# Layer 2's plain group mixed: two chunks stay fp32, two come in two parts

## The edit

Layer 2's group 2 is of the new kind "mixed": its first two chunks stay fp32, its last two come in two parts, the rounded copy by ScalarE and the subtraction by GpSimd. The product is one VectorE instruction into the same slot as before; the slot is free when TensorE and GpSimd have both read their chunks. Layer 3's group 2 stays plain. Weights are staged in a new chunk order (whole chunks last), with one DMA for the split ones and one for the whole ones per layer, and a new number of split chunks in layer 2 (14 instead of 12). `pool_ready` and `plain_ready` become one semaphore.

```diff
-SPLIT = (0, 1, 3)
-NS = len(SPLIT)
-PLAIN = 2
+MIXED = 2
+PARTS = {1: 2, 2: 0}
...
-    return ("vector", "pool", "plain", "pool")[q]
+    return ("vector", "pool", "mixed" if PARTS[layer] else "plain", "pool")[q]
+
+def parts(i, layer, q):
+    k = kind(i, layer, q)
+    return slice(G, G) if k == "plain" else slice(G - PARTS[layer], G) if k == "mixed" else slice(0, G)
...
-POOL_NO, VECTOR_NO, PLAIN_NO = numbered("pool"), numbered("vector"), numbered("plain")
-SPLIT_NO, SLOT_NO = numbered("pool", "vector"), numbered("pool", "plain")
+POOL_NO, VECTOR_NO, PLAIN_NO = numbered("pool", "mixed"), numbered("vector"), numbered("plain", "mixed")
+SPLIT_NO, SLOT_NO = numbered("pool", "vector", "mixed"), numbered("pool", "plain", "mixed")
...
-                for n, q in enumerate(SPLIT):
-                    sp.dma_start(WS[:, w, n, :, :], wd[:, G * q:G * q + G, :]).then_inc(ws_loaded[w], 16)
-                sp.dma_start(WF[:, w, :, :], wd[:, G * PLAIN:G * PLAIN + G, :]).then_inc(wf_loaded[w], 16)
+                n = NP[w + 1]
+                sp.dma_start(WS[w + 1], wd[:, 0:n, :]).then_inc(ws_loaded[w], 16)
+                sp.dma_start(WF[w + 1][:, :, :], wd[:, n:G * Q, :]).then_inc(wf_loaded[w], 16)
...
-                    if kind(*before) == "plain":
+                    if kind(*before) != "pool":
                         dve.wait_ge(plain_used, PLAIN_NO[before] + 1)
-                    else:
+                    if kind(*before) != "plain":
                         dve.wait_ge(low_by_pool, POOL_NO[before] + 1)
...
-                nc.gpsimd.tensor_tensor(ZL[:, n % LSLOTS, :, :], ZS[:, m % PSLOTS, :, :], ZH[:, n % HSLOTS, :, :],
+                c = parts(*g)
+                nc.gpsimd.tensor_tensor(ZL[:, n % LSLOTS, c, :], ZS[:, m % PSLOTS, c, :], ZH[:, n % HSLOTS, c, :],
                                         ALU.subtract).then_inc(low_by_pool, 1)
...
-                nc.scalar.activation(ZH[:, n % HSLOTS, :, :], src, ACT.Copy).then_inc(high_ready, 1)
+                nc.scalar.activation(ZH[:, n % HSLOTS, c, :], src, ACT.Copy).then_inc(high_ready, 1)
...
                 if live(i - 3):
                     relu(i - 3, 2)
+                if live(i - 1):
+                    high(i, 1, 2)
                 if live(i - 2):
                     copy_operand(i, 2, 1)
...
-                if q == PLAIN:
-                    plain(g, acc, WF[:, layer - 1, :, :], False)
-                else:
-                    k = SPLIT.index(q)
-                    wh, wl = WH[:, layer - 1, k, :, :], WL[:, layer - 1, k, :, :]
+                if kind(*g) in ("plain", "mixed"):
+                    plain(g, acc, WF[layer], range(parts(*g).start), False)
+                if kind(*g) != "plain":
+                    k = ORDER[layer].index(G * q + parts(*g).start)
+                    wh, wl = WH[layer][:, k:k + G, :], WL[layer][:, k:k + G, :]
                     split_high(g, acc, wh, wl, q == 0)
                     split_low(g, acc, wh, q == Q - 1)
```

More of the change, by code:

```diff
@@ L46, in kind, with chunk_order @@
         return "plain" if i < HEADS else "pool"
-    return ("vector", "pool", "plain", "pool")[q]
+    return ("vector", "pool", "mixed" if PARTS[layer] else "plain", "pool")[q]
+def parts(i, layer, q):
+    k = kind(i, layer, q)
+    return slice(G, G) if k == "plain" else slice(G - PARTS[layer], G) if k == "mixed" else slice(0, G)
+def chunk_order(layer):
+    whole = [G * MIXED + c for c in range(G - PARTS[layer])]
+    return [c for c in range(G * Q) if c not in whole] + whole
+ORDER = {layer: chunk_order(layer) for layer in (1, 2)}
+NP = {layer: G * (Q - 1) + PARTS[layer] for layer in (1, 2)}
 GROUPS = [(i, layer, q) for i in range(TILES + 2) for layer in range(3) if live(i - layer)
@@ L85, in cin_kernel @@
         W1H, W1L = sb("W1H", [128, G, OUT], f32r), sb("W1L", [128, G, OUT], f32r)
-        WF = sb("WF", [128, 2, G, OUT])
-        WH = sb("WH", [128, 2, NS, G, OUT], f32r)
-        WL = sb("WL", [128, 2, NS, G, OUT], f32r)
+        WF = {n: sb(f"WF{n}", [128, G * Q - NP[n], OUT]) for n in (1, 2)}
+        WH = {n: sb(f"WH{n}", [128, NP[n], OUT], f32r) for n in (1, 2)}
+        WL = {n: sb(f"WL{n}", [128, NP[n], OUT], f32r) for n in (1, 2)}
         bias_sb = sb("bias_sb", [128, 3])
@@ L105, in cin_kernel @@
         W1T = X[:, 2, 1, :].rearrange("p (g o) -> p g o", g=G)
-        WS = X[:, 3, :, :].rearrange("p (w n) (g o) -> p w n g o", w=2, g=G)
+        staged = X[:, 3, :, :].rearrange("p j (g o) -> p (j g) o", g=G)
+        WS = {1: staged[:, 0:NP[1], :], 2: staged[:, NP[1]:NP[1] + NP[2], :]}
         OUTS = X[:, 0, 0:2, :].rearrange("p a (b c) -> p (a b) c", b=2)
@@ L127, in cin_kernel @@
         narrow_ready, narrow_used = sem("narrow_ready"), sem("narrow_used")
-        plain_ready, plain_used = sem("plain_ready"), sem("plain_used")
-        pool_ready, vector_ready = sem("pool_ready"), sem("vector_ready")
+        product_ready, vector_ready = sem("product_ready"), sem("vector_ready")
+        plain_used = sem("plain_used")
         high_ready, high_used = sem("high_ready"), sem("high_used")
@@ L140, in wait_low @@
         def wait_low(engine, g):
-            if kind(*g) == "pool":
+            if kind(*g) == "vector":
+                engine.wait_ge(low_by_dve, VECTOR_NO[g] + 1)
+            else:
                 engine.wait_ge(low_by_pool, POOL_NO[g] + 1)
-            else:
-                engine.wait_ge(low_by_dve, VECTOR_NO[g] + 1)
         def wait_relu(engine, i, layer):
@@ L204, in _ @@
                     if t >= XSLOTS:
-                        sp.wait_ge(pool_ready, POOL_NO[t - XSLOTS + 2, 2, Q - 1] + 1)
+                        sp.wait_ge(product_ready, SLOT_NO[t - XSLOTS + 2, 2, Q - 1] + 1)
                     load_x(t)
@@ L236, in low_weights @@
                 dve.wait_ge(w_high, w + 1)
-                nc.vector.tensor_tensor(WL[:, w, :, :, :], WS[:, w, 0:NS, :, :], WH[:, w, :, :, :],
-                                        ALU.subtract).then_inc(w_low, 1)
+                nc.vector.tensor_tensor(WL[w + 1][:, :, :], WS[w + 1], WH[w + 1][:, :, :], ALU.subtract).then_inc(w_low, 1)
             def product(i, layer, q):
@@ L259, in product @@
                     before = SLOTTED[m - PSLOTS]
-                    if kind(*before) == "plain":
+                    if kind(*before) != "pool":
                         dve.wait_ge(plain_used, PLAIN_NO[before] + 1)
-                    else:
+                    if kind(*before) != "plain":
                         dve.wait_ge(low_by_pool, POOL_NO[before] + 1)
-                done = plain_ready if kind(*g) == "plain" else pool_ready
-                nc.vector.tensor_tensor(ZS[:, m % PSLOTS, :, :], h, x, ALU.mult).then_inc(done, 1)
+                nc.vector.tensor_tensor(ZS[:, m % PSLOTS, :, :], h, x, ALU.mult).then_inc(product_ready, 1)
             def narrow(i):
@@ L366, in wait_use @@
                 else:
-                    act.wait_ge(pool_ready, POOL_NO[i, layer, 2 * lay + 1] + 1)
+                    act.wait_ge(product_ready, SLOT_NO[i, layer, 2 * lay + 1] + 1)
             def copy_operand(i, layer, lay):
@@ L391, in high @@
                     wait_low(act, SPLITS[n - HSLOTS])
-                if kind(*g) == "pool":
-                    act.wait_ge(pool_ready, POOL_NO[g] + 1)
-                    src = ZS[:, SLOT_NO[g] % PSLOTS, :, :]
-                else:
-                    act.wait_ge(vector_ready, VECTOR_NO[g] + 1)
-                    src = ZP[:, :, :]
-                nc.scalar.activation(ZH[:, n % HSLOTS, :, :], src, ACT.Copy).then_inc(high_ready, 1)
+                c = parts(*g)
+                if kind(*g) == "vector":
+                    act.wait_ge(vector_ready, VECTOR_NO[g] + 1)
+                    src = ZP[:, c, :]
+                else:
+                    act.wait_ge(product_ready, SLOT_NO[g] + 1)
+                    src = ZS[:, SLOT_NO[g] % PSLOTS, c, :]
+                nc.scalar.activation(ZH[:, n % HSLOTS, c, :], src, ACT.Copy).then_inc(high_ready, 1)
             def relu(t, layer):
@@ L426, in high_weights @@
             def high_weights(w):
-                act.wait_ge(ws_loaded[w], 16 * NS)
-                nc.scalar.activation(WH[:, w, :, :, :], WS[:, w, 0:NS, :, :], ACT.Copy).then_inc(w_high, 1)
+                act.wait_ge(ws_loaded[w], 16)
+                nc.scalar.activation(WH[w + 1][:, :, :], WS[w + 1], ACT.Copy).then_inc(w_high, 1)
             copy_operand(0, 0, 0)
@@ L464, in _ @@
                 if live(i - 2):
+                    high(i, 2, 2)
                     high(i, 2, 3)
@@ L477, in wait_bank, with plain @@
                 return ACC[n % BANKS][:, :]
-            def plain(g, acc, w, first):
-                pe.wait_ge(plain_ready, PLAIN_NO[g] + 1)
+            def plain(g, acc, w, chunks, first):
+                pe.wait_ge(product_ready, SLOT_NO[g] + 1)
                 m = SLOT_NO[g]
-                for c in range(G):
```

(26 more changed lines are left out.)

## The computation

```python
for i in range(n):
    H = h.shape[1]                                   # 32, 64, 64
    Wk = Ws[i].reshape(Ws[i].shape[0], H, M)         # 128 x H x 32
    xk = relu(einsum('bhd,bmd,ohm->bod', h, x0, Wk) + bs[i][None, :, None])
    if i != n - 1:
        half = xk.shape[1] // 2
        outs.append(xk[:, :half]); h = xk[:, half:]
    else:
        outs.append(xk)
return concatenate([o.sum(axis=-1) for o in outs], axis=1)
```

## Baseline

| | |
|---|---|
| time, median of 3 (lowest to highest) | 1797.07 us (1795.3 to 1797.59) |
| the profiled execution | 1795.95 us, span 1794.2 us |
| granted TensorE clock, mean | 0.993 |
| VectorE, GpSimd, ScalarE busy | 93%, 82%, 68% |

### Profiler output for the unedited kernel

The page is one execution under the profiler, slowest core; times in us unless marked ns, Lnnn a source line. Parts: engine busy times, 40 slices in busy tenths (PEclk is TensorE's granted clock), DMA queues, the critical chain, the costliest instruction groups (busy, mean ns, idle before and its releaser), DMA issues.

```text
span 1794.2 us, 18303 instructions
## 1 busy us (share of the span) xinstructions
PE 1763.8 (98%) x6532; PEld 1233.3 (69%) x6532; DVE 1675.3 (93%) x915; ACT 1216.6 (68%) x1090; POOL 1463.1 (82%) x322
## 2 busy tenths in 40 slices
PE   5999999999999999999999999999999999999998
PEld 3667767776776677677677767766776776777675
DVE  5999999999999999999999999999999999999995
ACT  3676776677667767767766776677677677667763
POOL 2788888888888888888888888888888888888885
PEclk8999999999999999999999999999999999999999
DMA  6333333323324323333333233243233332332310
GB/s 237 133 116 104 133 95 125 132 87 134 132 80 138 126 88 132 115 106 132 93 128 132 86 135 131 80 138 126 90 132 111 109 132 91 130 133 85 135 27 21
DMA packets 54171, 205.82 MB, mean 115 GB/s; under 512 B 10688, under 2 KB 11584, under 8 KB 45632
## 3 DMA queue, kind: packets, MB, share of 16 engines
q1 hardware_dynamic: 54080, 204.65, 34.3%
HBM read 153.75 MB, written 0.52 MB: 86 GB/s over the span
## 4 chain that ended last, share of the span: by engine, by line
PE 98%; DMA 1%; DVE 0%; ACT 0%; SPq 0%; issue 0%; ACTq 0%; DVEq 0%
PE ACC L483 25%; PE ACC L490 23%; PE ACC L492 23%; PE ACC L499 23%; PE ACC L505 3%; DMA X<-in_xrows 1%; DVE ZS L265 0%; ACT ZH L398 0%; DVE ZL L281 0%; ACT HP L382 0%; SPq L165 0%; ACT R L410 0%; ACT H L415 0%; DVE S L295 0%; ACT R L419 0%
## 5 line engine op out<-in xcount | busy, mean ns | idle before, releaser
L356 POOL TENSOR_TENSOR ZL<-ZS,ZH 128x2048 fp32r<-128x2048 f32 x318 | 1462.9, 4619 | 322.7 <-ACT ZH L398 320.6
L265 DVE TENSOR_TENSOR ZS<-HP,X 128x2048 f32<-128x2048 f32 x448 | 1011.5, 2281 | 93.2 <-PE ACC L483 76.7
L398 ACT ACTIVATE ZH<-ZS 128x2048 fp32r<-128x2048 f32 x318 | 606.0, 1906 | 21.7 <-DVE ZS L265 20.1
L490 PE MATMUL ACC<-ZH,WL 128*128 128x512 f32 x1536 | 474.6, 431 | 10.1 <-ACT ZH L398 10.1
L382 ACT ACTIVATE HP<-H 128x512 f32<-128x512 f32 x256 | 153.9, 601 | 475.1 <-DVE ZS L265 465.9
L483 PE MATMUL ACC<-ZS,WF 128*128 128x512 f32 x1024 | 460.2, 592 | 0.0
L499 PE MATMUL ACC<-ZL,WH 128*128 128x512 f32 x1536 | 421.2, 396 | 3.1 <-DVE ZL L281 3.1
L492 PE MATMUL ACC<-ZH,WH 128*128 128x512 f32 x1536 | 422.4, 397 | 0.0
L490 PEld LDWEIGHTS ACC<-ZH,WL 128*128 128x128 f32 x1536 | 290.3, 189 | 131.2 <-issue 71.5
L499 PEld LDWEIGHTS ACC<-ZL,WH 128*128 128x128 f32 x1536 | 288.4, 188 | 74.5 <-DVE ZL L281 4.0
L492 PEld LDWEIGHTS ACC<-ZH,WH 128*128 128x128 f32 x1536 | 289.7, 189 | 70.7
(11 more groups left out here) (31 smaller groups left out, 384.7 us busy)
## 6 DMA issues: line engine op xcount, KB each, us to landing
X<-in_xrows SPq DMA_DIRECT2D x62, 2048.0 KB, 7.6
H<-H SPq DMA_DIRECT2D x256, 128.0 KB, 2.3
XD<-in_xdup SPq DMA_DIRECT2D x64, 256.0 KB, 2.9
H<-H SPq DMA_DIRECT2D x256, 64.0 KB, 2.0
X<-in_xrows SPq DMA_DIRECT2D x4, 1024.0 KB, 8.2
X<-in_w SPq DMA_DIRECT2D x7, 256.0 KB, 10.0
WF<-in_w SPq DMA_DIRECT2D x2, 256.0 KB, 11.6
out<-X SPq DMA_DIRECT2D x3, 128.0 KB, 1.8
```

What stands on the lines that cost most here:

```text
L265: nc.vector.tensor_tensor(ZS[:, m % PSLOTS, :, :], h, x, ALU.mult).then_inc(done, 1)
L356: nc.gpsimd.tensor_tensor(ZL[:, n % LSLOTS, :, :], ZS[:, m % PSLOTS, :, :], ZH[:, n % HSLOTS, :, :], ALU.subtract).then_inc(low_by_pool, 1)
L398: nc.scalar.activation(ZH[:, n % HSLOTS, :, :], src, ACT.Copy).then_inc(high_ready, 1)
L490: nc.tensor.matmul(acc, wl[:, c, :], ZH[:, n % HSLOTS, c, :], start=(first and c == 0), stop=False)
```

## Expected

The prediction took TensorE to bound the kernel: 0.32 us less per tile, times 64 tiles, is 20 us less, with the other engines' added work not holding it up. It expected 1777 us, between 1773 and 1789.

## Measured

New time over old: 0.9883, so faster.

The changed kernel takes 1776.17 us (median of 4 runs, 1776.07 to 1776.48) against 1797.33 us before; the ratio is 0.9883, 95% interval [0.9869, 0.9897]. The profiled execution has 1776.09 us, a span of 1774.3 us (19.9 less than before) and a mean granted TensorE clock of 0.992 of 2.4 GHz.

A forecast was written before the change was run, and what follows sets the result against it.

The forecast's parts named there:

- The price per tile: TensorE, layer 2: a chunk takes 0.86 us as fp32, 0.70 split; two chunks save 0.32 us per tile, 20 us over 64.
- TensorE bounds: Whole kernel: TensorE is busy 1763.8 us of a 1794.2 us span, and 98% of the last chain is its own work.
- No price for going from one form to the other inside a group: TensorE's stream: the passage between forms is inside the measured times and occurs as often as before.
- GpSimd has room for a half subtraction: GpSimd per tile: 2.3 us more work, 1.97 us wait filled, rest pushed 0.3 us; load 22.9 to 25.2 of 27.7 us.
- VectorE can follow: VectorE gets nothing new and waits 1.26 us per tile for a layer 3 slot, so it can run 0.32 us faster.
- The way to slower: GpSimd, over 90% loaded, falls behind; TensorE waits for low parts some 0.6 us per tile: 1815 us; slower had chance 0.09.

## Review

### Why the prediction was right

**The main cause: TensorE does each of the two changed chunks faster as three split matmuls than as one fp32 matmul, which it runs in two passes, in all 64 tiles, and TensorE's stream had no gaps.** The prediction gave 0.86 us for an fp32 chunk and 0.70 for a split one, 0.32 us per tile and 20 us in all: 1777 us. Measured: the tile fell from 27.32 to 26.99 us, the steady 61 tiles lost 0.320 us each, and the time is 1776.17 us. The price per tile is what the prediction had right; that the whole time agrees to 1 us is in part luck, since runs of the kernel before spread over 2.8 us. The proof is a kernel with all that the change added, but with TensorE's four fp32 chunks put back: 1796.12 us, ratio to before 0.9995 [0.9986, 1.0004]. The whole gain was gone.

**TensorE bounds, and its price is read from the starts of its matmuls.** It held up: from 80 to 1690 us neither trace shows a matmul that waited for another engine. A matmul's listed duration (592 ns for an fp32 pass, 396 for a split one) overlaps the next; the distances between starts (0.43 and 0.233 us) gave the price to a hundredth. The Trainium skill, page "Perfetto Trace Analysis", section "Identifying the Most-Contended Engine", says that the matmul busy share is not a good measure of how close a kernel is to roofline, the most that the chip can do, and tells to use MFU, the share of peak arithmetic, and the weight loads' busy share instead. This trace agrees on the first: the matmul busy share stayed at 98% while the time fell by 1.2%. The loads' share rose from 69% to 71%, but the rest of it up to 100% was no free time, since the matmuls followed each other without a wait. MFU is in no profile here.

**No price for going from one form to the other inside a group.** The prediction took this passage to cost no more than before. It held up: the mixed group took 3.11 us, which is four fp32 passes and six split matmuls (4 x 0.43 + 6 x 0.233). With only one chunk changed it took 3.26 us, and the kernel 1784.04 us, a little over half of the gain.

**GpSimd has room for a half subtraction.** It held up, with two sizes off. The half one took 2.43 us, not 2.3; between starts it took about 2.38 (20.74 us for five in a row, less four whole ones at 4.59), so beyond the wait of 1.97 us that it filled the next one is pushed by about 0.4 us, not 0.3. The room was also smaller than the prediction had it: it set 25.2 us of work against a tile of 27.7 us, which is the whole time over 64, while the steady tile takes 26.99 us, of which 1.6 us of waiting are left. With the added work of ScalarE and GpSimd left out and the same number and form of matmuls, the kernel took 1773.01 us. Its steady tiles were 1.6 us shorter in all; the 0.02 us per tile lie in the mixed group, the rest of the tile took 23.88 us in both, and whether the added work makes the 0.02 us stays open.

**VectorE can follow.** It held up: its wait for a layer 3 slot went from 1.26 to 0.94 us. It had nothing new to do, and the trace from 300 to 1500 us shows no wait of VectorE for the slot that is now held for GpSimd too.

**The way to slower: GpSimd falls behind and TensorE waits for low parts, some 0.6 us per tile (1815 us).** It did not come at this load, but it is real and near. With two chunks of layer 3 split as well, GpSimd ran without a gap, the tile took 27.64 us, TensorE waited for it, and the kernel took 1814.74 us, slower than before the change. That this is the prediction's 1815 us is chance: it was worked out for one half subtraction, and here there are two. So the change stops short of the point where GpSimd sets the pace; what one chunk of layer 3 would do was not run.

### What to carry to other kernels

When one engine's stream has no gaps, price the exchange by the distance between starts in that stream, and then ask of each engine that gets work whether its load per tile stays under the new, shorter tile. Here one half subtraction per tile, which brought GpSimd to 25.2 us of a 27.0 us tile, was all but free. A second one, with two chunks of layer 3 split as well, left GpSimd no gap, made the tile 27.64 us and the kernel 39 us slower than with one. Sum back-to-back work by distances between starts too: for that kernel the durations of GpSimd's subtractions gave 28.0 us a tile and 1839 us, where 27.64 and 1814.74 were measured.

### What the runs showed of the hardware that was not expected

Listed durations of GpSimd's subtractions grow when it has no gaps, though their pace does not. A whole one is listed with 4626 ns on average in the changed kernel and with 4736 in the kernel that splits two chunks of layer 3 as well, where GpSimd has no gaps. But three whole ones in a row took 13.76 us before, 4.59 each, and at 4.59 for a whole and 2.38 for a half one the five and two of a tile without gaps come to 27.71 us, where the tile took 27.64. The Trainium skill, page "GPSIMD Engine Reference", section "3.1 Elementwise — side-by-side cycle accounting", gives 4497 ns for an addition of two tensors of 2048 fp32 on GpSimd and 2293 on VectorE. The changed kernel's trace has 4626 for GpSimd's subtraction, some 3% more, and 2282 for VectorE's product.

VectorE's products, which read one operand from PSUM and one from SBUF, did not slow down beside a busier GpSimd: 2279 ns with GpSimd busy 83% of the span (the kernel without the added work), 2282 at 91% (the changed kernel), 2283 at 97% (layer 3 mixed too).

```profile
L280 DVE TENSOR_TENSOR ZS<-HP,X 128x2048 f32<-128x2048 f32 x448 | 1017.0, 2283 | 106.3 <-PE ACC L503 61.3 <-POOL ZL L372 29.1 <-DMA X<-in_xrows 8.6
```

This line is from the groups of VectorE in the kernel with layer 3 mixed too (busy time, mean ns of one, idle before, releasers). What is new there is 29.1 us of waiting for slots that GpSimd had not released, and not slower work.
